# Two cross-attention and expert layers on eight cores: loads, statistics and queries of the first layer put in another order

## The chip, the cores and the metric

One Trainium2 chip, all eight of its cores, each running the same program on its own share of the data. The metric is the device time of the slowest core in microseconds (us). A core has five engines that run their own instruction streams and meet only at semaphores: PE (TensorE: matmuls), DVE (VectorE: reductions, element-wise work), ACT (ScalarE: activations, copies), POOL (GpSimd: element-wise work, here normalising rows), and SP (SyncE: here it only issues DMAs, in the order of its code). ACT issues a few DMAs too.

## The reference

Four residual blocks over x (4 batches of 512 rows of 128), with a context of 154 rows of 96 for each batch:

```python
x = x + xattn0(layernorm(x), ctx, ctx)     # 16 heads of 8, softmax over 154 keys
x = x + ffn0(layernorm(x))                 # 8 experts, each takes at most 256 of 2048 rows
x = x + xattn1(layernorm(x), ctx)          # 8 heads of 64
x = x + ffn1(layernorm(x))                 # 16 experts in 4 groups, best 4, plus a shared one
```

A core owns 256 of the 2048 rows. Whether a row finds room at its expert in ffn0 depends on every row before it, so each core computes the first attention for all four batches, and the rest for its own rows alone. The first attention is where this change lies.

## The kernel before, in words

The first attention of a core is 8 **jobs**, k = 0 to 7: job k is batch b = k // 2 and half of its heads (k % 2). A job has three kinds of work on PE. *Maxima*: 8 pairs of matmuls of 308 columns (`maximum`, L798), each reduced on DVE (L1267) to the largest score of each row. *Scores*: 10 tiles of 512 columns (`score`, L814), each exponentiated on ACT (L545). *Values*: 3 groups of 4 products with the values (`unit`, L827). The maxima of a job are turned on PE (`maxima_turn`, L852), negated and copied by ACT into `negm` (`negated`, L536), and sent by DMA into four rows of the stacked queries `asked` (`load_negated`, L359; for job 0 by ACT, L576), so that the score matmul subtracts them.

The order is written out by hand in **beats**. Beat t holds score t (10 to a job); the other work has offsets in the tables ahead of the build: `MAX_AT` (job k's maxima at 10k - 18 to 10k - 9, for job 2 at `THIRD_MAX_AT`, beats 5 to 12), `MAX_TURN` -7 and `MAX_OUT` -6 (job k's maxima turned at 10k - 7, negated at 10k - 6, so job 2's at beats 13 and 14), for job 0 `FIRST_TURN` at beat -8. Score 10k waits until the negated maxima of job k have landed.

Queries of batch 0 are made directly. For batches 1 to 3 the steps are: DVE takes the statistics of the rows (`stats`, L1210 to L1215, at `STATS_AT`), POOL takes a power and normalises four tiles (`rows_scaled`, L401 and L409), PE turns them (`turn_in`, L711, at `TURN_AT`), ACT copies them (`turned`, L490, at `TURNED_AT`), PE multiplies by the weights (`queries`, L739, at `QUERIES_AT`), ACT makes the high half in 16 bits (`query_high`, L494, at `HIGH_AT`) and DVE the low half (`query_low`, L1227, at `LOW_AT`; for batch 1 PE and ACT, L941 and L560, at `LOW1`). SP then writes the parts to HBM (`write_queries`, L339: two DMAs of the high half, one of the low) and reads them back stacked (`stack_queries`, L346: two DMAs). Keys go the same way once, for batches 1 to 3 (`stack_keys`, L363, four DMAs).

What decides the place of a transfer is the order of SP's code, in which each wait holds back all that stands behind it. `load_queries(b)` is both writes and the stack in one piece. The loop over the jobs issues, for job 1, the negated maxima, batch 2's queries and then `xr`, the 1 MB of turned input that the routing of ffn0 needs from beat 28 on; for job 2 the negated maxima, batch 3's queries and the first of four parts of late weights (596 KB each); and so on.

## Time and profile before

| | us |
|---|---|
| median of 3 runs | 159.16 (158.66 to 159.88) |
| profiled execution, whole time | 158.15 |
| its span on the slowest core (core 1) | 156.4 |
| spans of the other cores | 152.3 to 155.4 |
| PE busy on core 1 | 139.6 (89%) |
| DVE, ACT, POOL busy on core 1 | 107.5, 84.9, 34.9 |

The whole time is that of the slowest core with what lies around its span, 1.75 us here. A start time in a row is counted from the start of that core's span. Of the page's 40 slices PE is at 80% or more in most; the fourteenth, about 51 to 55 us, has it at 50 to 60%, the lowest after the first 12 us.

### The profile page before, as it was taken

Reading aid. Unit: us, or ns where it says so; the run is one execution under the profiler, and the core shown is the slowest. Engines: PE = TensorE matmul, PEld = TensorE weight load, DVE = VectorE, ACT = ScalarE, POOL = GpSimd, SP = SyncE. Lnnn points to the kernel's source line nnn. Section 1 sums busy time; section 2 is a strip of 40 time slices with the busy share of each in tenths; the row PEclk is TensorE's granted clock in tenths of the full one; section 3 lists DMA queues with packets and bytes.
Section 4 is the critical chain, followed back from the end, with each engine's and each line's share of the span. In section 5 each row is a group of like instructions: output and inputs, shape, how many; then the busy total and the mean of one; then the engine's idle time right before and its main releaser. Section 6 shows DMA issues by size and latency. Waiting matters only on the chain.

```text
span 156.4 us, 2669 instructions; the slowest of 8 cores (152.3 to 156.4 us)
## 1 busy us (share of the span) xinstructions
PE 139.6 (89%) x909; PEld 77.8 (50%) x909; DVE 107.5 (69%) x312; ACT 84.9 (54%) x186; POOL 34.9 (22%) x44
## 2 busy tenths in 40 slices
PE   6859968988898598989989999999999999999892
PEld 1523826633342143345444343223638689977791
DVE  5488696856985347498586797585666587354882
ACT  3438514575665256574475657877340569415920
POOL 5439980087910580000100000000000300001000
PEclk9999999999999879999999999999999999999999
DMA  4851215310258375005009004000000000000001
GB/s 88 221 189 21 81 29 117 113 48 0 69 144 234 131 221 161 33 0 162 0 2 302 17 3 123 0 6 0 0 0 0 4 0 0 0 4 2 0 0 34
DMA packets 7552, 10.01 MB, mean 64 GB/s; under 512 B 2060, under 2 KB 6148, under 8 KB 7412
## 3 DMA queue, kind: packets, MB, share of 16 engines
q1 hardware_dynamic: 6944, 9.33, 20.4%
q10 hardware_dynamic: 596, 0.53, 1.4%
q8 instruction: 7, 0.11, 0.3%
q14 instruction: 5, 0.04, 0.1%
HBM read 8.12 MB, written 1.67 MB: 63 GB/s over the span
## 4 chain that ended last, share of the span: by engine, by line
PE 64%; DVE 13%; DMA 9%; issue 4%; ACT 4%; POOL 3%; SPq 1%; DVEq 0%; POOLq 0%; ACTq 0%
PE banks L827 12%; PE banks L814 8%; PE banks L798 6%; DVE mx L1267 6%; DMA asked<-negm 4%; PE banks L730 4%; DMA xs<-x 3%; PE banks L1150 3%; PE banks L1085 3%; PE banks L1059 3%; PE banks L1179 2%; PE banks L750 2%; POOL xn L409 2%; PE banks L859 2%; PE banks L684 2%
## 5 line engine op out<-in xcount | busy, mean ns | idle before, releaser
L1267 DVE TENSOR_REDUCE mx<-banks 128x4 f32<-128x616 f32 x64 | 48.9, 795 | 21.1 <-PE banks L798 20.7
L545 ACT ACTIVATE pt<-banks 128x512 f32<-128x512 f32 x80 | 45.3, 594 | 24.1 <-PE banks L814 23.9
L814 PE MATMUL banks<-asked,keys 128*128 128x512 f16 x80 | 30.7, 388 | 3.8 <-DMA asked<-negm 2.5
L798 PE MATMUL banks<-keys,asked 128*128 128x308 f16 x128 | 27.6, 299 | 2.6 <-DVE mx L1267 2.5
L827 PE MATMUL banks<-pt,v 128*32 128x512 f32 x192 | 26.4, 623 | 0.3 <-DVE ao L1284 0.3
L814 PEld LDWEIGHTS banks<-asked,keys 128*128 128x128 f16 x80 | 8.1, 103 | 23.2 <-ACT pt L545 11.5
L798 PEld LDWEIGHTS banks<-keys,asked 128*128 128x128 f16 x128 | 11.8, 101 | 13.8 <-DVE mx L1267 5.4
L445 POOL TENSOR_TENSOR rstd<-ve,consts_f 128x2 f32<-128x2 f32 x3 | 2.2, 720 | 73.2 <-DVE ve L1215 56.9
L409 POOL TENSOR_SCALAR xn<-xs,mv,rstd 128x128 f32<-128x128 f32 x12 | 9.4, 794 | 0.3
L584 ACT ACTIVATE oT<-banks 128x512 f32<-128x512 f32 x8 | 4.8, 597 | 7.5 <-PE banks L827 7.5
L684 PE MATMUL banks<-zeros 128*128 128x512 bf16 x24 | 7.3, 441 | 1.2 <-DVE zeros L1230 1.2
L442 POOL TENSOR_SCALAR xr<-xr,w_first_s 128x2048 f32<-128x2048 f32 x1 | 5.4, 5446 | 9.1 <-DMA xr<-xT 9.1
L827 PEld LDWEIGHTS banks<-pt,v 128*32 128x32 f32 x192 | 3.9, 109 | 6.8 <-ACT pt L545 4.1
L401 POOL TENSOR_TENSOR rstd<-ve,consts_f 128x4 f32<-128x4 f32 x4 | 4.1, 1022 | 12.1 <-DVE ve L1215 12.0
L730 PEld LDWEIGHTS banks<-wvr,ctx_wide 112*128 112x128 f32 x48 | 5.8, 192 | 0.6 <-DVE xs L1361 0.5
L711 PE MATMUL banks<-consts_f,xn 128*128 128x128 f32 x16 | 3.3, 295 | 3.1 <-DVE xn L1222 1.9
L730 PE MATMUL banks<-wvr,ctx_wide 112*128 112x36 f32 x48 | 5.9, 272 | 0.1
L1210 DVE BATCH_NORM_STATS2 st<-xs 128x6 f32<-128x128 f32 x20 | 4.4, 278 | 2.0 <-DMA xs<-x 2.0
L1391 DVE TENSOR_TENSOR mxr<-banks,lnT 128x256 f32<-128x256 f32 x8 | 3.4, 422 | 2.4 <-PE banks L889 2.2
L859 PE MATMUL banks<-consts_f,oT 128*128 128x128 f32 x32 | 4.9, 276 | 0.1
L1278 DVE RECIPROCAL rec<-banks 128x32 f32<-128x32 f32 x8 | 2.8, 349 | 3.2 <-PE banks L859 3.2
L1024 PEld LDWEIGHTS banks<-w_late_s,mxr 128*128 128x128 f32 x32 | 4.0, 191 | 1.7 <-issue 1.7
(229 smaller groups left out, 223.1 us busy)
## 6 DMA issues: line engine op xcount, KB each, us to landing
w_late_s<-w_late SPq DMA_DIRECT2D x4, 596.0 KB, 4.3
q_parts<-qp SPq DMA_DIRECT2D x9, 128.0 KB, 2.3
asked<-q_parts SPq DMA_DIRECT2D x6, 192.0 KB, 3.0
xs<-x SPq DMA_DIRECT2D x4, 256.0 KB, 7.5
xr<-xT SPq DMA_DIRECT2D x1, 1024.0 KB, 7.2
consts_b<-const_b SPq DMA_DIRECT2D x1, 608.0 KB, 6.3
wkv<-w_kv SPq DMA_DIRECT2D x1, 451.5 KB
k_parts<-kp SPq DMA_DIRECT2D x3, 115.5 KB
```

Source lines behind the costliest of these rows:

```text
L409: g.tensor_scalar(xn[:, b, i, :], xs[:, t, :], mv[:, t, 0:1], rstd[:, t:t + 1], ALU.subtract, ALU.mult).then_inc(s["ln_xnp"], 1)
L442: g.tensor_scalar(xr[:], xr[:], bo0c, None, ALU.add).then_inc(s["xr_bias"], 1)
L545: a.activation(pt0[:, t % PT, :], ps[SCORES[t % 2]], ACT.Exp, scale=SCALE0).then_inc(s["a_exp"], 1)
L584: a.activation(oT[:, k % 2, :], ps[VALUES], ACT.Copy).then_inc(s["a_oT"], 1)
L684: mm(ps[bank], zeros[:, 0:P], zeros[:], start=True, stop=True)
L730: last = mm(ps[VALUES_BANK[b]][:, w * n:(w + 1) * n], ctx_wide[:, b, WINDOW_AT[w]:WINDOW_AT[w] + P], weights[:, WINDOWS[w][1]], start=True ...
L798: last = mm(ps[MAXIMA[t % 2] + r][:, 0:2 * NK], qst[:, b, g, i * P:(i + 1) * P], kst[:, key_at(b, g), r * 2 * NK:(r + 1) * 2 * NK], start= ...
L814: mm(ps[SCORES[t % 2]], kst[:, key_at(b, g), j * P:(j + 1) * P], qst[:, b, g, :], start=True, stop=True).then_inc(s["a_s"], 1)
L827: last = mm(ps[VALUES][c:c + VW, :], v0[:, k // 2, 2 * (k % 2) + g, 2 * ENTRY[j, z]:2 * ENTRY[j, z] + 2] .rearrange("p a w -> p (a w)"), p ...
L859: last = transpose(ps[VALUES][:, q * P:(q + 1) * P], oT[:, k % 2, q * P:(q + 1) * P], ident)
L1059: last = mm(ps[MAXIMA[n % 2] + r][:, 0:2 * NK], rows1[:, i * P:(i + 1) * P], folded[:, 2 * g + r], start=True, stop=True)
L1267: v.reduce_max(mx[:, k % 2, :, m % 2, m // 2].rearrange("p (r a) -> p r a", r=2), banks[:, at:at + 2, 0:2 * NK].rearrange("p r (a k) -> p ...
```

## The change: what it does

- The statistics of batch 2 move on DVE from beat 2 to beat -17, behind the second maximum of job 0. Those of batch 3 stay at beat 8.
- Batch 1's query product and high half move from beat -7 to -12, its low half from -4 to -10: ahead of the turning of job 0's maxima (-8) instead of behind it. The values of batch 1 move one beat ahead.
- Batch 2's turning, copy, query product, high and low half move two beats ahead (turn at beat 5, low half at beat 9).
- On SP, batch 1's parts are written between the stacking of the keys of heads 1 and 2; `xr` stands directly behind job 1's negated maxima; and job 2's and job 3's negated maxima stand ahead of the stacks of batch 2 and 3, which they stood behind.

```diff
-VALUES_AT = {(0, 0): -17, (0, 1): -16, (1, 0): -6, (1, 1): -5, (2, 0): 0, (2, 1): 1, (3, 0): 39, (3, 1): 40}
+VALUES_AT = {(0, 0): -17, (0, 1): -16, (1, 0): -7, (1, 1): -6, (2, 0): 0, (2, 1): 1, (3, 0): 39, (3, 1): 40}
...
-STATS_AT = {2: 2, 8: 3}
-DIRECT_LOW, LOW1, LOW1_OUT = 2, -4, -4
+STATS_AT = {-17: 2, 8: 3}
+DIRECT_LOW, LOW1, LOW1_OUT = 2, -10, -10
...
-TURN_AT, TURNED_AT = {-14: 1, 7: 2, 15: 3}, {-13: 1, 8: 2, 16: 3}
-QUERIES_AT, HIGH_AT, LOW_AT = {-7: 1, 9: 2, 17: 3}, {-7: 1, 10: 2, 18: 3}, {11: 2, 19: 3}
+TURN_AT, TURNED_AT = {-14: 1, 5: 2, 15: 3}, {-13: 1, 6: 2, 16: 3}
+QUERIES_AT, HIGH_AT, LOW_AT = {-12: 1, 7: 2, 17: 3}, {-12: 1, 8: 2, 18: 3}, {9: 2, 19: 3}
...
-            for a in range(GH):
-                stack_keys(a)
-            load_queries(1)
+            stack_keys(0)
+            stack_keys(1)
+            write_queries(1, 0)
+            write_queries(1, 1)
+            stack_keys(2)
+            stack_keys(3)
+            stack_queries(1)
             for k in range(JOBS):
                 if k:
                     load_negated(k)
-                if 0 < k < B - 1:
-                    load_queries(k + 1)
                 if k == 1:
                     sp.dma_start(xr[:], xT).then_inc(s["ld_xr"], 16)
+                if 1 < k < B:
+                    stack_queries(k)
+                if 0 < k < B - 1:
+                    write_queries(k + 1, 0)
+                    write_queries(k + 1, 1)
```

What it moves can be seen in the issue order of two engines. Lines of the changed kernel below the tables are numbered differently: SP's stay or fall by up to 5, PE's rise by 2.

On SP, before, from the stacking of the keys on: `asked<-negm` is a job's negated maxima, `q_parts<-qp` the writing of queries, `asked<-q_parts` the stacking.

```order
L363 DMA keys<-k_parts 24x12x154 x4
L339 DMA q_parts<-qp 16x8x512 x3
L346 DMA asked<-q_parts 96x2x512 x2
L359 DMA asked<-negm 4x8x128
L339 DMA q_parts<-qp 16x8x512 x3
L346 DMA asked<-q_parts 96x2x512 x2
L376 DMA xr<-xT 128x2048
L359 DMA asked<-negm 4x8x128
L339 DMA q_parts<-qp 16x8x512 x3
L346 DMA asked<-q_parts 96x2x512 x2
L379 DMA w_late_s<-w_late 128x1192
L359 DMA asked<-negm 4x8x128
```

The same piece of SP now:

```order
L358 DMA keys<-k_parts 24x12x154 x2
L339 DMA q_parts<-qp 16x8x512 x3
L358 DMA keys<-k_parts 24x12x154 x2
L346 DMA asked<-q_parts 96x2x512 x2
L354 DMA asked<-negm 4x8x128
L373 DMA xr<-xT 128x2048
L339 DMA q_parts<-qp 16x8x512 x3
L354 DMA asked<-negm 4x8x128
L346 DMA asked<-q_parts 96x2x512 x2
L339 DMA q_parts<-qp 16x8x512 x3
L381 DMA w_late_s<-w_late 128x1192
L354 DMA asked<-negm 4x8x128
```

The second `asked<-negm` (job 2's) had a stack and `xr` directly ahead of it; now the writes of batch 2 stand there, and `xr` has moved ahead of those.

On PE, before, between batch 1's turning (L711) and the first score: L852 turns job 0's maxima, L739 is batch 1's query product, L941 its low half, L730 the values.

```order
L711 MATMUL banks<-consts_f,xn 128x128 x4
L961 MATMUL banks<-blk,w_first_s 112x128
L798 MATMUL banks<-keys,asked 128x308 x10
L852 MATMUL banks<-consts_f,mx 32x128
L798 MATMUL banks<-keys,asked 128x308 x2
L739 MATMUL banks<-lnT,w_first_s 128x512
L798 MATMUL banks<-keys,asked 128x308 x2
L730 MATMUL banks<-wvr,ctx_wide 128x36 x8
L798 MATMUL banks<-keys,asked 128x308 x2
L941 MATMUL banks<-qp,minus 128x512
L798 MATMUL banks<-keys,asked 128x308 x4
```

The same piece of PE now:

```order
L713 MATMUL banks<-consts_f,xn 128x128 x4
L963 MATMUL banks<-blk,w_first_s 112x128
L800 MATMUL banks<-keys,asked 128x308 x4
L741 MATMUL banks<-lnT,w_first_s 128x512
L800 MATMUL banks<-keys,asked 128x308 x2
L943 MATMUL banks<-qp,minus 128x512
L800 MATMUL banks<-keys,asked 128x308 x4
L854 MATMUL banks<-consts_f,mx 32x128
L800 MATMUL banks<-keys,asked 128x308 x2
L732 MATMUL banks<-wvr,ctx_wide 128x36 x4
L800 MATMUL banks<-keys,asked 128x308 x2
L732 MATMUL banks<-wvr,ctx_wide 128x36 x4
```

The query product and its low half have passed the turning of job 0's maxima, and the values are in two halves with a maximum between.

## Rows read from the trace of the kernel before

**Rows 1.** The cores: span and mean granted clock.

```profile
core 1: 156.4 us, clock 0.988
...
core 5: 155.4 us, clock 0.987
```

**Rows 2.** Core 1, SP's queue in time: start, issuing time, line, transfer.

```profile
32.49 0.71 SPq L359 DMA_DIRECT2D asked<-negm  x1
39.07 3.58 SPq L339 DMA_DIRECT2D q_parts<-qp  x3
44.37 0.81 SPq L346 DMA_DIRECT2D asked<-q_parts  x2
45.22 0.45 SPq L376 DMA_DIRECT2D xr<-xT  x1
45.79 0.70 SPq L359 DMA_DIRECT2D asked<-negm  x1
```

**Rows 3.** Core 1, around beat 20: ACT, PE and POOL in time.

```profile
44.59 0.25 ACT L536 ACTIVATE negm<-banks 32x128 f16<-32x128 f32 x1
...
52.57 5.45 POOL L442 TENSOR_SCALAR xr<-xr,w_first_s 128x2048 f32<-128x2048 f32 x1 [9.08 <-DMA xr<-xT]
52.62 0.39 PE L814 MATMUL banks<-asked,keys 128*128 128x512 f16 x1 [2.46 <-DMA asked<-negm]
```

**Rows 4.** Core 4, waits of PE: us in total, times, longest.

```profile
PE banks L814 <- DMA asked<-negm: 1.0, 1, 1.0
```

**Rows 5.** Core 5, PE: scores of beats 20 and 24.

```profile
53.24 0.39 PE L814 MATMUL banks<-asked,keys 128*128 128x512 f16 x1 [2.52 <-DMA asked<-negm]
...
56.82 0.38 PE L814 MATMUL banks<-asked,keys 128*128 128x512 f16 x1
```

**Rows 6.** Core 1, PE: scores of beats 24, 30 and 34.

```profile
57.78 0.38 PE L814 MATMUL banks<-asked,keys 128*128 128x512 f16 x1
...
64.37 0.39 PE L814 MATMUL banks<-asked,keys 128*128 128x512 f16 x1
...
68.46 0.38 PE L814 MATMUL banks<-asked,keys 128*128 128x512 f16 x1
```

**Rows 7.** Core 1, one window: busy by engine, granted clock, DMA.

```profile
53.00:58.00 5.00, 5.00 (x27) 1.89 (x25) 2.67 (x4) 2.79 (x5) 5.00 (x1) 0.66 0.45 126
```

**Rows 8.** Core 1, beats 2 to 14: DVE, POOL and PE in time.

```profile
30.17 0.86 DVE L1210 BATCH_NORM_STATS2 st<-xs 128x6 f32<-128x128 f32 x4
...
31.80 1.04 POOL L401 TENSOR_TENSOR rstd<-ve,consts_f 128x4 f32<-128x4 f32 x1 [8.98 <-DVE ve L1215]
32.94 3.12 POOL L409 TENSOR_SCALAR xn<-xs,mv,rstd 128x128 f32<-128x128 f32 x4
...
41.36 0.74 DVE L1227 SCALAR_TENSOR_TENSOR qp<-banks,w_first_s,qp 128x512 f16<-128x512 f32 x1
...
43.68 0.38 PE L814 MATMUL banks<-asked,keys 128*128 128x512 f16 x1
```

**Rows 9.** Core 1, waits of PE from 26 to 62 us.

```profile
PE banks L711 <- POOL xn L409: 0.9, 2, 0.4
```

**Rows 10.** Core 1, before the first score: DVE, PE and ACT's queue.

```profile
17.46 0.80 DVE L1267 TENSOR_REDUCE mx<-banks 128x4 f32<-128x616 f32 x1 [0.87 <-PE banks L798]
18.55 5.28 DVE L1267 TENSOR_REDUCE mx<-banks 128x4 f32<-128x616 f32 x7 [0.28 <-PE banks L798]
...
22.82 1.02 PE L739 MATMUL banks<-lnT,w_first_s 128*128 128x512 f32 x2
...
23.05 1.09 ACTq L576 DMA_DIRECT2D asked<-negm  x1
...
27.47 0.38 PE L814 MATMUL banks<-asked,keys 128*128 128x512 f16 x1
```

**Rows 11.** The page's DMA issues: KB each, median us from issue to landing.

```profile
q_parts<-qp SPq DMA_DIRECT2D x9, 128.0 KB, 2.3
asked<-q_parts SPq DMA_DIRECT2D x6, 192.0 KB, 3.0
```

More of the change, by code:

```diff
@@ L347, in stack_queries @@
                         .then_inc(s[f"q_st{2 * b + h}"], 16)
-            def load_queries(b):
-                write_queries(b, 0)
-                write_queries(b, 1)
-                stack_queries(b)
             def load_negated(k):
```

## The prediction

> **What bounds the kernel now.** I read the spans of the cores first: the slowest is core 1 at 156.4 us, then core 5 at 155.4 [rows 1]. On both, PE is busy nine tenths of the time, so what counts is where PE stands still. In the list of PE's waits the longest one inside the first attention is the score of beat 20, which waits for the negated maxima of job 2: 2.46 us on core 1, 2.52 on core 5, 1.0 on core 4 [rows 3 to 5]. The reader is to see in SP's queue why. ACT had negated them at 44.59 plus 0.25, so 44.84. SP, however, was still behind the writing of batch 2's queries; it issued their stack at 44.37, `xr` at 45.22, and the negated maxima, 8 KB, only at 45.79 [rows 2]. POOL starts on `xr` at 52.57 and PE on the score at 52.62 [rows 3]: the small transfer landed when the 1 MB ahead of it had. PE had ended its work at 50.16 (52.62 less 2.46).
>
> The DMA page of the Trainium skill (DMA: Bandwidth & Descriptors, "Queues, rings and completion order") says that each DMA engine takes the descriptors of one issuing engine's ring in order. By that rule the maxima had to sit behind `xr`, and this trace agrees, with 52.62 against 52.57.
>
> After that stall core 1 has a half-speed stretch: the window from 53 to 58 us shows a granted clock of 0.66, a mean of stretches at 2.4 and 1.2 GHz [rows 7]. From beat 20 to beat 24 it takes 5.16 us (52.62 to 57.78), where core 5, after a wait as long, takes 3.58 (53.24 to 56.82) [rows 3, 5, 6]. So the slow clock costs core 1 another 1.58. From beat 24 to the end the two cores agree: 156.4 less 57.78 is 98.6, 155.4 less 56.82 is 98.6. What is won before beat 24 should therefore reach the end whole.
>
> **The wait of beat 20.** Now SP issues job 1's negated maxima, then `xr`, then waits for batch 2's halves, writes them, and takes job 2's maxima. `xr` goes out at about 33 (32.49 plus 0.71, less a little) and needs, as before, 7.35 us (45.22 to 52.57), so it is done by 40.5. The writes of batch 2 wait behind it in the rings; the last is issued when the low half is ready, near 40, and lands at 40 + 0.6 + 2.3 = 42.9 at the latest [rows 11]. Job 2's maxima are negated near 44, find SP idle and nothing ahead of them. Their own flight is not measured alone: below it is bounded by nothing longer than the 2.3 of a 128 KB write, above by the 4.4 us in which job 0's, issued at 23.05, had landed for a score at 27.47 that shows no wait [rows 10]. So they land at 46.3 to 48.8, and beat 20 comes at 49.3 or later (below). The wait goes whole: 2.46 on core 1, 2.52 on core 5, 1.0 on core 4. The slow stretch goes with it, since PE no longer stands still there: 1.58 on core 1 alone. If it stays, it costs the same 1.58.
>
> Some comes back. After the stall DVE and ACT had caught up, and beats 20 to 24 ran in 3.58. The four beats 30 to 34 take 4.09 (64.37 to 68.46) [rows 6], but hold a turned logit tile and the routing of batch 0 as well. I take 0.2 back, between 0 and 0.5.
>
> **Beats 2 to 14.** Before, DVE took batch 2's statistics at 30.17, POOL followed from 31.80 to 36.06, and PE, which had the turning of these rows at beat 7, stood 0.9 us in two gaps for them [rows 8, 9]. POOL had idled 8.98 us for those statistics, since 22.82; with them there early it does its 4.3 us of work from 23 to 27, and the turning at beat 5 finds its input. It needs job 1's negation (ACT, near 32.2, beat 4), which is due just then. The gap is gone, yet DVE is next: from the first maximum of job 2, near 32, it has 8 maxima at 0.755 (5.28 / 7, [rows 10]), batch 3's statistics (1.5, as batch 2's take from 30.17 to POOL's start) and the low half (0.74): 8.3 us without a gap, and PE delivers its second to fourth maximum late, since the turning, four value products and the query product stand between. Laying the pieces one behind the other I get the eighth maximum done at 42.1 and beat 14 at 43.0, against 43.68 [rows 8]. So 0.7 is gained by beat 14, of which about 0.3 comes from before the first score. Bounds: 1.5 (the 0.9, the 0.3 and what DVE may win) and -0.65 (next part, if nothing of it is won back).
>
> **Before the first score.** Batch 2's statistics, 1.5 us, now stand between the second and third maximum of job 0. DVE idled there 0.87 and 0.28 [rows 10], so 0.35 is left over. The query product (1.02) and the low half are pushed between maxima that DVE paces at 0.755 while PE needs about 0.3 for each; with two pairs of banks I put that at 0.3. So job 0's maxima turn 0.65 later and are sent at 23.7 instead of 23.05. What lies between the turning and the first score has lost the same query product and low half, so PE comes to beat 0 at 27.2 instead of 27.47. With a flight of 2.3 to 4.4 us the maxima land at 26.0 to 28.1: no wait at the likelier end, 0.9 at the other.
>
> The keys of heads 2 and 3 and the stack of batch 1 go out behind the writes: last write near 24.7, landed at 27.0, stack issued at 27.2, landed at 30.2 [rows 11], for a use near 31.7. No cost; if batch 1's low half came 1.5 us later there would be one. The later weights keep their distance from the negated maxima of job 3, which SP now issues ahead of the stack of batch 3. POOL's 5.45 us on `xr` moves to about 43, where nothing waits for it until beat 28.
>
> **The sum.** Beat 14 0.7 earlier, the wait gone, 0.2 given back. Core 1: 156.4 - 0.7 - 2.46 - 1.58 + 0.2 = 151.9. Core 5: 155.4 - 0.7 - 2.52 + 0.2 = 152.4. Core 5 is then the slowest, 4.0 below core 1 before. The profiled execution would be 158.15 - 4.0 = 154.15. The median of the runs lies 1.0 above that execution, so 159.16 - 4.0 = 155.2 us. One thing in this is not firm: whether the slow stretch was in the runs that gave the median. Without it the slowest core gains 3.0, and the median would be 156.2.
>
> **Rivals.**
>
> A: *only the waits, no more.* Beats 2 to 14 gain nothing, or the maxima of job 0 come late by up to 0.9, and no slow stretch was there to win. Then the gain is 2.52 - 0.2 - (0 to 0.65), 1.7 to 2.3: 156.9 to 157.5. For it: DVE is nearly full in both versions. Against: the 0.9 of PE's gaps.
>
> B: *a new wait at beat 22.* The stack of batch 2 now goes behind job 2's negated maxima. Issued near 44.5 to 45.3, with 3.0 to land, it arrives at 48.3; job 4's first maximum is at about 51. If that transfer takes 2.7 us more than the median it decides. Priced at 1.5, the time is 156.7.
>
> C: *slower.* By the ring order rule of the same section of the Trainium skill, whatever stands behind `xr` waits for it, and it now stands ahead of batch 2's writes. As a mechanism of this kernel: if `xr` and the writes drag so that the stack of batch 2 starts only after another 7.35, it lands at 45.3 + 7.35 + 3.0 = 55.6 instead of 48.3, PE stands at beat 22 from 51 to 55.6, 4.6 us, which with another slow stretch (1.58) takes back the 4.0 and adds 2.2: 161.3. It decides from a landing at 55 on. Against it: `xr` goes out twelve microseconds before that stack.
>
> D: *more.* DVE finds its maxima sooner than I laid them out, beat 14 gains 1.5 and nothing is given back: 154.2.
>
> E: *it does not do what it says.* Job 2's maxima fly longer than 5.3 us even alone, so PE waits at beat 20 still. Job 0's flight of at most 4.4 speaks against it. Price: half of the wait, 156.5.
>
> **How the numbers follow.** Forecast 155.2: 0.60. A 0.14, B 0.05, E 0.04, C 0.03, D 0.14. The range takes in D with half a microsecond below, and A, B, E up to 157.2: 153.7 to 157.2. About 1% (1.6 us) is what a measurement here can tell from no change; faster by more means under 157.57. All of the forecast, D, B, E and most of A lie there: 0.90 faster, 0.07 same, 0.03 slower.
>
> **What would show it.** In the trace of the changed kernel: beat 20's score without a wait for `asked<-negm`, at 49 to 50 us on core 1 or wherever its beat 14 plus 6.5 falls; `xr` issued near 33; no wait of PE's L711 for POOL at batch 2's turning; beat 0 within 0.3 of before; beat 24 to the end again 98.6; granted clock near 1.0 from 50 to 58 on all cores. Wrong would make it: a wait at beat 0, 5, 10 or 22 for a DMA of `asked`, DVE without a gap through beat 14 that ends later than 43, or another slow stretch.

## The result: 154.25 us after 158.91

| | before | after |
|---|---|---|
| median of the runs, us | 158.91 (158.52 to 159.88, 4 runs) | 154.25 (154.01 to 154.54, 4 runs) |
| ratio, 95% interval | | 0.9716 (0.9683 to 0.9748) |
| profiled execution, whole time | 158.15 | 154.54 |
| its slowest core's span | 156.4 (core 1) | 152.7 (core 2) |

The forecast was 155.2, in a range of 153.7 to 157.2. The time lies in the range, 0.95 below the forecast. The ratios leave out executions that took over 1.5% longer than the kernel's fastest or in which one die ran over 1% longer than the other at a lower clock; the medians below leave out only the three of 172 us and more.

The profile of the changed kernel, its cores first: span, and mean granted clock.

```profile
core 1: 152.3 us, clock 1.000
core 2: 152.7 us, clock 0.998
...
core 5: 152.1 us, clock 0.998
```

The other five span 150.9 to 152.3, and no core has a clock below 0.998, where cores 1 and 5 stood at 0.988 and 0.987 before [rows 1].

The waits of PE on core 2 between 13 and 62 us (the engine and line that wait, for whom: us in total, times, longest):

```profile
PE banks L800 <- DVE mx L1269: 2.4, 3, 1.0
PE banks L854 <- DVE mx L1269: 0.6, 1, 0.6
PE banks L943 <- ACT qp L496: 0.5, 1, 0.5
...
```

The four waits left out are for ACT, 0.2 to 0.4 each. There is no DMA in the list, and none on any other core in that stretch: the 2.46 us for `asked<-negm` [rows 3] are gone. SP's queue says why (issue start, time in the queue):

```profile
33.35 0.69 SPq L354 DMA_DIRECT2D asked<-negm  x1
34.09 0.44 SPq L373 DMA_DIRECT2D xr<-xT  x1
37.73 3.87 SPq L339 DMA_DIRECT2D q_parts<-qp  x3
45.37 0.69 SPq L354 DMA_DIRECT2D asked<-negm  x1
46.11 0.93 SPq L346 DMA_DIRECT2D asked<-q_parts  x2
```

`xr` now goes out 11 us before job 2's negated maxima, not 0.57 us before them [rows 2]. PE, core 2: the first maximum, the low half of batch 1's queries, the turning of job 0's maxima, and the scores of beats 0, 14, 20 and 24.

```profile
14.76 0.43 PE L800 MATMUL banks<-keys,asked 128*128 128x308 f16 x2
...
22.68 0.39 PE L943 MATMUL banks<-qp,minus 128*128 128x512 f16 x1 [0.52 <-ACT qp L496]
...
24.23 0.29 PE L854 MATMUL banks<-consts_f,mx 128*32 128x128 f32 x1 [0.63 <-DVE mx L1269]
...
28.33 0.38 PE L816 MATMUL banks<-asked,keys 128*128 128x512 f16 x1
...
44.19 0.38 PE L816 MATMUL banks<-asked,keys 128*128 128x512 f16 x1
...
50.60 0.39 PE L816 MATMUL banks<-asked,keys 128*128 128x512 f16 x1
...
54.17 0.38 PE L816 MATMUL banks<-asked,keys 128*128 128x512 f16 x1
```

In these two profiles a core's first maximum starts anywhere between 12.8 and 14.8 us. To compare kernels and cores, each time below is therefore counted from the core's own first maximum: core 2's beat 14 is at 44.19 less 14.76, 29.43. Counted in that way the cores of before agree to 0.02 wherever they neither wait for a DMA nor lose their clock, and a term of the forecast is a difference of two columns. A *slow-clock stretch* is a piece of time in which the granted clock is half of full, 1.2 GHz instead of 2.4. A profile shows each one; for a run without a profile a core counts as having one when its mean granted clock is below 0.992.

| from the first maximum, us | job 0's turning | beat 0 | beat 14 | beat 20 | beat 24 |
|---|---|---|---|---|---|
| before, core 1 | 7.82 | 12.85 | 29.06 | 38.00 | 43.16 |
| before, core 5 | 7.82 | 14.52 | 30.74 | 39.74 | 43.31 |
| before, the other six | 7.82 | 12.85 | 29.07 | 36.6 to 38.3 | 40.2 to 41.9 |
| after, core 1 | 9.24 | 13.34 | 29.19 | 35.60 | 39.17 |
| after, core 5 | 9.36 | 13.47 | 29.30 | 35.72 | 39.29 |
| after, the other six | 9.3 to 9.7 | 13.4 to 13.8 | 29.2 to 29.6 | 35.6 to 36.0 | 39.2 to 39.6 |

Core 1 against core 1, column by column: the changed kernel is 0.49 **late** at beat 0 and still 0.13 late at beat 14. It wins 2.53 at the wait (8.94 to 6.41 from beat 14 to 20) and 1.58 in the slow-clock stretch (5.16 to 3.57 from beat 20 to 24). From beat 24 to the end both take 98.6. Together that is -3.99, and its spans differ by 4.1. The slowest core of after is core 2, whose first maximum starts last of the eight (14.76) and which loses 0.37 by beat 14. The early part, in which a gain of 0.7 was forecast, lost.

### The profile page after: what moved, and what is told of

Same layout as the page of the kernel before. It is cut to its first block, busy times and chain, and to the rows that moved or that the text cites. A ratio compares the mean times of both kernels' runs of the same rounds, so it can differ in the third digit from the quotient of the medians.

```text
span 152.7 us, 2667 instructions; the slowest of 8 cores (150.9 to 152.7 us)
## 1 busy us (share of the span) xinstructions
PE 138.7 (91%) x907; PEld 78.0 (51%) x909; DVE 108.2 (71%) x312; ACT 84.7 (55%) x186; POOL 34.9 (23%) x44
## 3 DMA queue, kind: packets, MB, share of 16 engines
HBM read 8.12 MB, written 1.67 MB: 64 GB/s over the span
## 4 chain that ended last, share of the span: by engine, by line
PE 69%; DVE 14%; ACT 6%; issue 5%; DMA 3%; POOL 1%; SPq 0%; DVEq 0%; ACTq 0%; POOLq 0%
PE banks L829 14%; PE banks L816 10%; PE banks L800 8%; DVE mx L1269 6%; PE banks L732 3%; DMA xs<-x 3%; PE banks L1152 3%; PE banks L1087 3%; PE banks L1061 3%; ACT pt L547 3%; PE banks L1181 2%; PE banks L752 2%; PE banks L861 2%; DVE ve L1217 2%; PE banks L741 2%
## 5 line engine op out<-in xcount | busy, mean ns | idle before, releaser
L1269 DVE TENSOR_REDUCE mx<-banks 128x4 f32<-128x616 f32 x64 | 49.5, 824 | 16.6 <-PE banks L800 16.4
L800 PE MATMUL banks<-keys,asked 128*128 128x308 f16 x128 | 26.9, 295 | 3.2 <-DVE mx L1269 3.0
L829 PE MATMUL banks<-pt,v 128*32 128x512 f32 x192 | 25.6, 604 | 0.3 <-DVE ao L1286 0.3
L686 PEld LDWEIGHTS banks<-zeros 128*128 128x128 bf16 x24 | 2.8, 120 | 4.4 <-issue 2.2
```

Of the source, the lines that this page charges most:

```text
L686: mm(ps[bank], zeros[:, 0:P], zeros[:], start=True, stop=True)
L800: last = mm(ps[MAXIMA[t % 2] + r][:, 0:2 * NK], qst[:, b, g, i * P:(i + 1) * P], kst[:, key_at(b, g), r * 2 * NK:(r + 1) * 2 * NK], start= ...
L829: last = mm(ps[VALUES][c:c + VW, :], v0[:, k // 2, 2 * (k % 2) + g, 2 * ENTRY[j, z]:2 * ENTRY[j, z] + 2] .rearrange("p a w -> p (a w)"), p ...
L1269: v.reduce_max(mx[:, k % 2, :, m % 2, m // 2].rearrange("p (r a) -> p r a", r=2), banks[:, at:at + 2, 0:2 * NK].rearrange("p r (a k) -> p ...
```

## The experiments

Twelve kernels ran. Each started from before, from after, or from the kernel named in its text, as its diff says, and each ratio is against before on the same chip. Times marked "from the first maximum" are read as in the table above.

**Only the order of SP.** Before with SP's code of after, tables as before.

```diff
-            for a in range(GH):
-                stack_keys(a)
-            load_queries(1)
+            stack_keys(0)
+            stack_keys(1)
+            write_queries(1, 0)
+            write_queries(1, 1)
+            stack_keys(2)
+            stack_keys(3)
+            stack_queries(1)
             for k in range(JOBS):
...
-                if 0 < k < B - 1:
-                    load_queries(k + 1)
                 if k == 1:
                     sp.dma_start(xr[:], xT).then_inc(s["ld_xr"], 16)
+                if 1 < k < B:
+                    stack_queries(k)
...
```

> The kernel before with the changed order on SP alone; the tables of beats stay as before. Times are counted from the first maximum on PE, where before has beat 0 at 12.85, beat 14 at 29.07 and the changed kernel 13.3 to 13.8 and 29.2 to 29.6. Theory (the order of the transfers is the whole gain): beat 14 stays at 29.07, beat 20 follows after 6.4 with no wait for the negated maxima, 35.5, so this is as fast as the full change or 0.3 us faster: 153.9 to 154.3. Rival (the tables are needed, since batch 2's halves come two beats later here and hold SP back): a wait of 0.5 to 1.5 us is left at beat 20, 155 to 156.

Measured: 154.74 us (154.12 to 156.76), ratio 0.9686 (0.9607 to 0.9764). From the first maximum: turning 7.82, beat 0 12.85, beat 14 29.07, beat 20 35.48, all but the last as before. So the order of SP alone brings what the whole change brings; beat 24 comes at 39.06, sooner than in the changed kernel. One cost of its own is visible. The waits of PE on core 1 hold a new one, for the stack of batch 1's queries, whose two writes now stand between the stacks of the keys:

```profile
PE banks L800 <- DMA asked<-q_parts: 0.5, 1, 0.5
PE banks L713 <- POOL xn L411: 0.4, 1, 0.4
```

On the eight cores it is 0.2 to 0.9, at beats 4 to 6. By beat 14 it is absorbed, since PE then stands less for POOL's rows at batch 2's turning (0.4 here, 0.9 before [rows 9]).

**Only the tables.** After with SP's code of before.

```diff
...
-                if k == 1:
-                    sp.dma_start(xr[:], xT).then_inc(s["ld_xr"], 16)
-                if 1 < k < B:
-                    stack_queries(k)
                 if 0 < k < B - 1:
-                    write_queries(k + 1, 0)
-                    write_queries(k + 1, 1)
+                    load_queries(k + 1)
+                if k == 1:
+                    sp.dma_start(xr[:], xT).then_inc(s["ld_xr"], 16)
```

> The changed kernel with SP's order of before. Theory (transfer order is the gain, the tables only bring the halves of batch 2 forward): job 2's negated maxima still stand behind the stack and the 1 MB, which itself goes out about 1 us sooner; PE waits 0.5 to 1.5 us at beat 20 and beat 14 is 0.3 later than before, so 156.5 to 158. Rival (the tables carry the gain, the earlier halves free SP in time): no wait at beat 20, 154.3.

Measured: 155.81 us (154.59 to 157.0), ratio 0.974 (0.966 to 0.9821). The early part is that of after: turning 9.24 to 9.67, beat 0 13.34 to 13.77, beat 14 29.2 to 29.6. The wait of beat 20 is nearly gone although SP's order is the old one. It is left on six cores, at 0.2 to 0.8; the longest, on core 6:

```profile
PE banks L814 <- DMA asked<-negm: 0.8, 1, 0.8
```

With batch 2's halves ready two beats sooner, SP gets through their writes and sends `xr` sooner: on core 6 at 29.45 from the first maximum, where before has it at 30.64. Job 2's maxima behind it land nearly in time. The kernel is faster than was expected of it. So neither half of the change is needed for most of the gain: with either of them alone the large transfer is over, or nearly, when beat 20 wants the small one.

**Only xr.** Before with two statements exchanged.

```diff
-                if 0 < k < B - 1:
-                    load_queries(k + 1)
                 if k == 1:
                     sp.dma_start(xr[:], xT).then_inc(s["ld_xr"], 16)
+                if 0 < k < B - 1:
+                    load_queries(k + 1)
```

> The kernel before with one line moved: the 1 MB of xr goes out ahead of batch 2's queries; the negated maxima of jobs 2 and 3 stay behind the stacks. Theory (only the 1 MB matters, the 384 KB stack is short): negated maxima issued near 45.2, landed by 48.5, no wait at beat 20; as fast as e1, 153.9 to 154.5. Rival (the stack matters too): 0.5 to 1 us of wait is left, 155.

Measured: 155.54 us (154.25 to 155.54, 3 runs), ratio 0.9722 (0.9641 to 0.9803). SP's queue on core 1:

```profile
33.64 0.46 SPq L374 DMA_DIRECT2D xr<-xT  x1
39.47 3.58 SPq L339 DMA_DIRECT2D q_parts<-qp  x3
44.75 0.81 SPq L346 DMA_DIRECT2D asked<-q_parts  x2
45.68 0.69 SPq L359 DMA_DIRECT2D asked<-negm  x1
```

The maxima still stand behind the stack and are issued at 45.68, against 45.79 before [rows 2]; counted from the first maximum that is 0.5 sooner, too little for a wait of 2.46. The 1 MB is gone from ahead of them, and PE waits for no DMA: beat 20 at 35.48 from the first maximum on the cores without a slow-clock stretch, beat 24 at 39.06. This is the plainest proof of what held beat 20. The median is above the 153.9 to 154.5 that was expected: 4 of the 24 cores have a slow-clock stretch, in the profile cores 2 and 4, both of them ahead of beat 0 (from 11.19 and 22.30 us). Of the three edits to SP's order it is the one that gave the gain; sending the maxima ahead of the stack added nothing that beat 20 shows.

**Twice the bytes ahead of the maxima.** The opposite direction: before, with the 1 MB sent twice. The second copy goes to a buffer that is free then, and DVE's first use of that buffer waits for it (not shown below). A milder form, 0.5 MB more into a buffer of its own, did not fit in SBUF and never ran.

```diff
                     sp.dma_start(xr[:], xT).then_inc(s["ld_xr"], 16)
+                    sp.dma_start(mxr[:].rearrange("p e n -> p (e n)"), xT).then_inc(s["ld_more"], 16)
```

> The kernel before with xr's 1 MB loaded a second time right behind it, into a tile that is only used from beat 69 on: twice the bytes ahead of job 2's negated maxima. Theory (they wait in the ring for all bytes ahead of them): PE's wait at beat 20 grows by 6.5 to 7.5 us on every core, from 1.0 to 2.7 to 7.5 to 10, and the time to 165 to 168. Rival (the wait comes from the late issue on SP, or from the negation): it grows only by the 0.45 of one more issue, 159.5.

Measured: 163.26 us, one run. The waits at beat 20 on cores 0 and 2, the longest and the shortest of the eight:

```profile
PE banks L815 <- DMA asked<-negm: 6.7, 1, 6.7
```

```profile
PE banks L815 <- DMA asked<-negm: 3.7, 1, 3.7
```

Core by core that is 1.0 to 5.4 us more than in before, 3.3 in the mean, one profile against one. The wait grows with the bytes ahead, on all eight cores, but by less than the 7.35 us that one copy of `xr` takes there, and less than was expected; how the two copies share the engines was not taken apart. Every core has a slow-clock stretch after the wait.

So much for the wait. The early part, in which the forecast was off, is taken apart by the kernels that follow.

**POOL's clearing held back.** After, with POOL's clearing of `v` (2304 words a row) made to wait for the statistics of batch 2.

```diff
+            pool.wait_ge(s["ln_ve0"], 3)
             g.memset(v0[:, 1:].rearrange("p b g e w -> p (b g e w)").bitcast(U32), 0).then_inc(s["filled"], 1)
```

> The changed kernel with one wait added on POOL: its clearing of the values' tile waits until DVE has ended batch 2's statistics. In the changed kernel the last instruction of these statistics, 4 numbers a row, lasts 2.1 to 2.5 us and ends with that clearing; elsewhere it lasts 0.17. Theory (DVE and POOL keep each other out of a shared way into SBUF, and the clearing holds it): it falls to 0.2 to 0.5, job 0's maxima turn about 1.0 us sooner than the changed kernel's 9.2 to 9.7 after the first maximum, beat 0 comes at 12.5 to 12.9, the time is 153.3 to 153.8. Rival (the query product on PE is what delays the turning): the instruction gets short but the turning stays at 9.2 or later.

Measured: 153.78 us (153.59 to 153.84), ratio 0.9636 (0.9567 to 0.9705). What to look at is one small instruction of DVE, the last of the statistics: it adds the epsilon to four numbers a row. In after, DVE on core 2 has (start, us)

```profile
17.95 2.31 DVE L1217 TENSOR_SCALAR ve<-mv 128x4 f32<-128x4 f32 x1
```

and POOL beside it

```profile
18.22 2.02 POOL L426 MEMSET v<- 128x2304 uint32 x1
20.30 2.65 POOL L428 MEMSET asked<- 32x3072 uint32 x1
```

The addition lasts until 20.26, the clearing until 20.24. PE's next maxima stand for the one that DVE holds behind it:

```profile
20.34 0.70 PE L800 MATMUL banks<-keys,asked 128*128 128x308 f16 x4 [1.04 <-DVE mx L1269]
```

With the clearing held back, the same two instructions on core 2 are

```profile
17.73 0.17 DVE L1218 TENSOR_SCALAR ve<-mv 128x4 f32<-128x4 f32 x1
```

```profile
17.96 2.02 POOL L427 MEMSET v<- 128x2304 uint32 x1
```

The addition takes 0.17 here (0.17 to 0.56 on the eight cores, against 2.07 to 2.49 in after). PE's gap of 1.04 is gone, the turning comes at 8.93 from the first maximum (8.84 on core 5) instead of 9.24 to 9.66, beat 0 at 13.03 (12.94) instead of 13.3 to 13.8, and beat 14 at 28.9 (28.8). That is 0.3 to 0.7 sooner, where 1.0 was expected: something else delays the turning too.

**The addition in another form.** After, with the epsilon added from a constant tile by a tensor-tensor addition, for batch 2 alone; POOL's clearing stays where it was.

```diff
+                if first == 2 * QT:
+                    tt(ve[:, at], mv[:, at, 1], eps[:], ALU.add).then_inc(s[f"ln_ve{k}"], 1)
+                else:
                     ts(ve[:, at], mv[:, at, 1], EPS, None, ALU.add).then_inc(s[f"ln_ve{k}"], 1)
```

> The changed kernel with one instruction of another form: where the statistics of batch 2 end with an addition of a constant to 4 numbers a row (a tensor with a scalar, 2.1 to 2.5 us beside POOL's clearing), they now add a tensor of constants. POOL is not held back. Theory (it is the form of the instruction that needs the way that POOL's clearing holds; a form with two inputs from SBUF does not need it beside a clearing, which reads nothing): it lasts under 0.3, the turning of job 0's maxima comes at 8.9 after the first maximum as with the clearing moved (e4), beat 0 at 13.0, time 153.7. Rival (DVE is shut out of SBUF by the clearing whatever its form): still 2 us or more, turning at 9.2 to 9.7, time 154.2.

Measured: 154.03 us (153.73 to 155.21, 6 runs), ratio 0.9722 (0.9653 to 0.9791). DVE and POOL on core 2:

```profile
17.45 0.24 DVE L1219 TENSOR_TENSOR ve<-mv,eps 128x4 f32<-128x4 f32 x1
```

```profile
17.61 2.02 POOL L427 MEMSET v<- 128x2304 uint32 x1
```

The clearing starts while the addition is under way (17.61, before 17.45 plus 0.24) and does not hold it. Turning 8.93, beat 0 13.03, beat 14 28.87, beat 24 38.86: the same as with the clearing held back. Two edits with nothing in common but this pair of instructions give the same times here, so it is the pair that cost the 0.3 to 0.7, and the form of DVE's instruction is enough to undo it. The kernel's whole time does not show it: its ratio is that of after (0.9716). 3 of its 48 cores have a slow-clock stretch, the one in the profile (core 1, from 10.78 us) ahead of the first maximum, where nothing differs from after but the filling of the constant tile. The Trainium skill (SBUF — State Buffer, "Who interferes with whom") says that `tensor_scalar` can use both of DVE's port pairs, one of which is GpSimd's, and that whoever issues first gets the shared pair for a whole instruction, while a tensor-tensor operation contends only with GpSimd's reads. A clearing reads nothing, and both kernels agree with that much. Who issued first cannot be read from the starts: in after DVE's record begins 0.27 ahead of the clearing's (17.95 and 18.22), and it is DVE that is held.

**Batch 1's queries back behind the turning.** After, with the query product and high half at beat -7, the low half at -4 and the values at -6, -5, as before.

```diff
-DIRECT_LOW, LOW1, LOW1_OUT = 2, -10, -10
+DIRECT_LOW, LOW1, LOW1_OUT = 2, -4, -4
...
-QUERIES_AT, HIGH_AT, LOW_AT = {-12: 1, 7: 2, 17: 3}, {-12: 1, 8: 2, 18: 3}, {9: 2, 19: 3}
+QUERIES_AT, HIGH_AT, LOW_AT = {-7: 1, 7: 2, 17: 3}, {-7: 1, 8: 2, 18: 3}, {9: 2, 19: 3}
```

> The changed kernel with batch 1's query product, halves and values at their old beats (behind the turning of job 0's maxima); all else as changed. Theory (the product and the wait of its low half for ACT cost DVE two gaps ahead of the turning, about 0.9 us): the turning comes at 8.3 to 8.7 after the first maximum instead of 9.2 to 9.7; beat 0 gains less, since the work stands behind it again, 13.2 to 13.5, and beat 14 stays near 29.2. On the clock: before had the half-speed stretch on 24 of 56 cores in its runs, the changed kernel on 0 of 32. If PE's light load between beats -13 and -8 brings it, it comes back here on 2 or more of 32, and the median goes to 154.5 to 155.5; rival: only the wait of beat 20 brought it, none here, 154.2.

Measured: 156.58 us (155.94 to 157.24), ratio 0.9895 (0.9826 to 0.9963), against 0.9716 for after: slower by some 2.3 us. Something else took over. The windows of core 2, PE's busy time first (PE, PEld, DVE, ACT, POOL, then granted clock, DMA share, GB/s):

```profile
14.00:19.00 5.00, 3.61 (x31) 3.29 (x31) 4.72 (x13) 2.63 (x8) 4.88 (x7) 1.00 0.22 63
19.00:26.00 7.00, 6.32 (x21) 2.58 (x19) 4.88 (x7) 0.95 (x2) 6.82 (x7) 0.51 0.13 29
```

The same two of after, core 2:

```profile
14.00:19.00 5.00, 4.94 (x38) 3.82 (x37) 4.46 (x15) 3.52 (x10) 4.82 (x8) 1.00 0.26 71
19.00:26.00 7.00, 4.81 (x33) 2.92 (x31) 5.82 (x10) 2.40 (x5) 6.76 (x6) 1.00 0.30 73
```

The granted clock is 0.51 from 19 us on: PE ran at 1.2 GHz, not 2.4, after a stretch in which it was busy 3.6 of 5 us (after: 4.9 of 5). 25 of the 32 cores of its four runs have such a stretch, none of the 32 of after. One of them ahead of beat 0 makes beat 0 come 1.67 later (core 5 of before, 14.52 against 12.85). Cores without one have beat 0 at 13.84 to 13.97, no sooner than after. So as long as DVE's long addition is there, moving the query product back brings nothing even on these: the turning stands at 8.8 or later. And the early query product does something else: it keeps PE at work.

**The same, with PE kept at work.** The kernel just told, with one product of zeros, 512 columns wide, added at each of the beats -13 to -9.

```diff
+                if -13 <= beat <= -9:
+                    pe.wait_ge(s["qd_low2"], 1)
+                    stay_awake(SCORES[0], 1)
```

> The kernel of e6 (batch 1's query product back behind the turning; half-speed stretches on 25 of 32 cores in its runs) with one product of zeros of 512 columns at each of beats -13 to -9, 0.22 us each at full clock, into a bank that is free then. It computes nothing that is used. Theory (PE's light load ahead of the turning brings the stretch, and in the changed kernel the query product fills it): at most 4 of 32 core records at 0.99 or below, and the median at 154.0 to 154.8 instead of 156.6. Rival (what brings it lies elsewhere, as in the order behind the turning): 15 or more of 32, median 156 to 157.

Measured: 155.41 us (155.4 to 156.5, 3 runs), ratio 0.9813 (0.967 to 0.9955). 2 of their 24 cores have a slow-clock stretch, where the kernel without the zeros has 25 of 32. In the window from 19 to 26 us core 1 has

```profile
19.00:26.00 7.00, 6.62 (x42) 3.80 (x39) 5.42 (x8) 1.48 (x5) 6.82 (x7) 1.00 0.17 36
```

So it was PE's idling that let the clock fall. The time is still above the 154.0 to 154.8 that was expected. The turning is at 8.8 to 9.0: without the query product the long addition costs 1.0 to 1.2 there. Beat 14 is still at 29.9 to 30.6, behind after's 29.2 to 29.6, because PE waits 0.3 to 0.8 at beats 4 to 6 for the stack of batch 1's queries, which now come late. The early query product is worth having in this combination for that reason as well.

**Batch 2's statistics behind the turning.** After, with the statistics at beat -6.

```diff
-STATS_AT = {-17: 2, 8: 3}
+STATS_AT = {-6: 2, 8: 3}
```

> The changed kernel with batch 2's statistics at beat -6, where DVE waits for PE's values and POOL has ended its clearings. Theory (the statistics cost 0.8 us where they stand, half of it behind the clearing): turning at 8.6 to 8.9 after the first maximum, beat 0 at 12.6 to 13.0, beat 14 at 28.5 to 28.9, time 153.4 to 153.8. Rival (DVE is as full there): what is won ahead of the turning is lost behind it, beat 0 at 13.4, time 154.2.

Measured: 158.4 us (158.06 to 158.56, 11 runs), ratio 1.0043 (1.0009 to 1.0076). The turning comes at 8.93, as in the two kernels that keep the statistics at -17 but mend the addition. So the statistics themselves cost the turning nothing. But at -6 the statistics delay a maximum for which PE stands, 1.65 us on every core, on core 1 from 25.57 to 27.22:

```profile
27.22 0.65 PE L800 MATMUL banks<-keys,asked 128*128 128x308 f16 x2 [1.65 <-DVE mx L1269]
```

Beat 0 is at 14.04 or later, 1.0 behind the two kernels that mend the addition, and then the clock falls. Core 1:

```profile
20.00:27.00 7.00, 4.43 (x33) 2.89 (x31) 5.74 (x16) 2.13 (x5) 2.02 (x2) 1.00 0.36 89
27.00:38.00 11.00, 10.73 (x43) 6.66 (x47) 4.24 (x7) 4.92 (x11) 5.79 (x12) 0.53 0.19 50
```

48 of 88 cores have such a stretch, in the profile five of eight, of 6.8 to 10.2 us, behind a gap that was the same on all eight. Beat 14 is at 29.9 on the cores without one and at up to 33.8 on those with the longest.

**Batch 2's statistics where they were.** After, with the statistics at beat 2 as before, and the turning still two beats ahead.

```diff
-STATS_AT = {-17: 2, 8: 3}
+STATS_AT = {2: 2, 8: 3}
```

> The changed kernel with batch 2's statistics back at beat 2. Theory (the early statistics are what lets the turning at beat 5 find its input; they cost 0.5 us ahead of the first score): beat 0 at 13.0 after the first maximum instead of 13.3 to 13.8, then PE stands 2.5 to 4 us at beat 5 for POOL, beat 14 at 30.5 to 32 instead of 29.2 to 29.6, time 155.5 to 157. Rival (DVE paces beats 5 to 14 anyhow and absorbs it): beat 14 at 29.5 or less.

Measured: 159.04 us, one run, where 155.5 to 157 was expected. PE waits for POOL's rows at the turning (core 2):

```profile
PE banks L713 <- POOL xn L411: 2.4, 4, 1.4
```

All eight cores have a slow-clock stretch after it, and beat 14 comes at 33.7 to 34.7 from the first maximum. On core 2 that is 5.5 behind the kernel with the addition in another form, which has the same turning and beat 0. PE's waits for POOL are 2.4 of it, and the slow clock is the likeliest cause of the rest. The earlier turning of batch 2 pays only with the early statistics; the two belong together.

**The statistics early, and nothing else of the tables.** Before, with SP's order of after, the statistics at -17, and POOL's clearing held back.

```diff
-STATS_AT = {2: 2, 8: 3}
+STATS_AT = {-17: 2, 8: 3}
...
+            pool.wait_ge(s["ln_ve0"], 3)
             g.memset(v0[:, 1:].rearrange("p b g e w -> p (b g e w)").bitcast(U32), 0).then_inc(s["filled"], 1)
```

> The kernel before with the changed order on SP and batch 2's statistics at beat -17 with POOL's clearing behind them (as in e4); all queries at their old beats. Theory (most of what the tables win in beats 0 to 14 is POOL's gap, and the statistics alone cost nothing ahead of the turning): turning at 7.8 to 8.0, beat 0 at 12.85 to 13.0, beat 14 at 28.2 to 28.7, time 153.5 to 154 unless the half-speed stretch returns; since DVE waits there without the query product, I expect it on 5 or more of 32 cores, and the median then at 154.5 to 156. Rival (the queries' move is needed for the gain): beat 14 stays at 29.0.

Measured: 153.42 us (153.31 to 153.98), ratio 0.966 (0.9581 to 0.9739). Turning 7.82, beat 0 12.85, exactly as before: the statistics between the second and the third maximum cost nothing at all. This settles how after's early part splits. From 7.82 to 8.93 is the query product and low half ahead of the turning, 1.11; from there to after's 9.2 to 9.7 is the long addition, 0.3 to 0.7 on top (alone it costs 1.0 to 1.2, as told, so that each covers a part of the other). A slow-clock stretch was expected on 5 or more of 32 cores, since the query product is not early here either; there are 2. Beat 14 is at 28.0 to 28.8: the gap before batch 2's turning is gone, and what spreads the cores is the wait for the stack, here on core 4:

```profile
PE banks L801 <- DMA asked<-q_parts: 1.0, 1, 1.0
```

**And the stacks of the keys first.** The kernel just told, with SP's four stacks of keys ahead of the writes again.

```diff
-            stack_keys(0)
-            stack_keys(1)
+            for a in range(GH):
+                stack_keys(a)
             write_queries(1, 0)
             write_queries(1, 1)
-            stack_keys(2)
-            stack_keys(3)
```

> The kernel of e11 with all four stackings of keys back ahead of batch 1's writes on SP. In e11 PE stood 0.3 to 1.1 us at beat 5 for the stack of batch 1, which SP issued behind the writes and the last two stackings of keys. Theory (each transfer behind those writes delays that stack by its own time): the stack is issued 0.5 to 1.0 us sooner, the wait at beat 5 is 0 to 0.3, beat 14 comes at 27.6 to 27.9 after the first maximum on every core instead of 28.0 to 28.8, the time is 152.8 to 153.3: the fastest of all here. Rival (DVE paces these beats): beat 14 stays at 28.0 or later, 153.4.

Measured: 153.18 us (152.46 to 153.94, 6 runs), ratio 0.9634 (0.9588 to 0.968), the lowest median of all: its interval lies just below after's (0.9683 to 0.9748), though after with the clearing held back has the same ratio (0.9636). PE's waits on core 0 from 13 to 62 us begin with these and hold no DMA:

```profile
PE banks L799 <- DVE mx L1268: 2.1, 6, 0.4
PE banks L874 <- ACT aoT L588: 0.4, 1, 0.4
```

On seven cores beat 14 comes at 27.7 to 27.9 and beat 24 at 37.7 to 37.9, 1.5 to 1.7 before after's. The median is only 1.1 below after's, because here PE still loses its clock early on some cores: 5 of 48 have a slow-clock stretch, core 3 in the profile, whose beat 0 comes at 14.52 and beat 14 at 29.32.

```profile
20.00:26.00 6.00, 5.18 (x21) 2.87 (x21) 4.36 (x6) 0.95 (x2) 5.82 (x5) 0.72 0.31 62
```

The two runs without a stretch on any core are 152.46 and 152.47.

## Why the prediction was right in its sum and wrong in a step

**The wait of beat 20: right.** 2.46 was to go on core 1, and nothing to take its place; 8.94 became 6.41 from beat 14 to 20. The cause, the 1 MB ahead on SP's queue, stands on three kernels: with it alone taken away the wait is gone, doubled the wait grows, and with it sent 1.2 us sooner (only the tables) at most 0.8 is left. The ring order that the prediction takes from the DMA page of the Trainium skill agrees with the direction of all three; why the second copy added 3.3 and not 7.35 stays open.

**The slow stretch after it: right, and too small.** 1.58 was to go on core 1, and went. The wait does not bring the stretch every time: in the profile of before core 2 stood longest at beat 20, 2.75, and kept its clock. The window of after, core 2:

```profile
53.00:58.00 5.00, 4.79 (x34) 2.46 (x32) 3.61 (x7) 3.34 (x8) 0.00 (x0) 1.00 0.55 159
```

shows 1.00 where there was 0.66 [rows 7]. But the prediction read a single profile and took the stretch for a matter of core 1 after the wait. In the runs of before beside the first four experiments 24 of 56 cores have one; with SP's order alone 5 of 32, in after 0 of 32. The prediction left open whether the runs that gave the median had it. They very likely did: in 36 of the 37 runs of before that stand beside the experiments, the slowest core is one with a clock below 0.992. And before's core 5 had one as well, an early one, which the prediction did not look for though [rows 1] gives its clock as 0.987:

```profile
20.00:26.00 6.00, 5.45 (x26) 3.39 (x26) 3.58 (x5) 0.95 (x2) 1.60 (x1) 0.72 0.32 69
```

That is why core 5, forecast at 152.4, came to 152.1 although its first maximum started 0.7 later and its early part lost. Slow stretches in the other runs of before are also the likeliest reason that the medians differ by 4.66 where the two profiled executions differ by 3.6. In the median of those 37 runs the slowest core spans 156.9 us, and the slowest core with a clock of 0.992 or more 154.5; the slowest core of after's four runs spans 152.2 to 152.7. Read so, the clock is about half of the gain, 2.4 us; that is an estimate from spans, not an experiment. That the early query product guards after against early stretches was no part of the prediction. With it 0 of 32 cores have one, without it 25 of 32, with zeros in its place 2 of 24. It is needed only beside the long addition: the kernel with the early statistics alone, in which both are gone, has 2 of 32.

**Before the first score: wrong.** This is the step that failed. It said: the turning of job 0's maxima 0.65 later, and beat 0 0.27 sooner. Measured: the turning 1.4 to 1.8 later, beat 0 0.5 to 0.9 later (the cores without a stretch before). Two of its terms failed.

- The statistics were put at 0.35, as 1.5 us of work less DVE's idle time. Without POOL's clearing beside them they cost 0 (turning at 7.82): on core 1 of the kernel with the statistics alone DVE goes on to the next maximum 1.3 us later, not 1.5, which the idle 0.87 and 0.28 nearly cover, and the next eight then take 5.93 without a gap instead of 0.80 and 5.28. With it, one addition of four numbers took 2.3 us instead of 0.17, and the turning lost 0.3 to 0.7. The trace of before had a hint: the same instruction of batch 1, on core 1, beside a clearing from 11.26 to 12.96.

```profile
12.42 0.66 DVE L1215 TENSOR_SCALAR ve<-mv 128x4 f32<-128x4 f32 x1
```

  0.66 for what takes 0.17 at beat 2 should have led to a look at what POOL does at the new place: in before it clears from 18.09 to 22.81, and the new place of the addition is at 18.
- The query product and low half were put at 0.3, since DVE paces the maxima. They cost 1.11. PE stands 0.52 for ACT's high half (the row of L943 above), DVE runs out of maxima twice (0.55 and 0.34 on core 2), and what it loses there it cannot make up.

That less work between the turning and beat 0 gives something back was right: 5.03 us from one to the other became 4.10. It was counted on a turning that was forecast too early.

**Beats 0 to 14: right.** 0.4 of the 0.7 was to come from here; 16.21 became 15.85, 0.36. The term "0.7 gained by beat 14" came out as 0.1 to 0.5 lost, inside its bounds of 1.5 and -0.65, on the side of the lower one, which was drawn for just this case.

**Given back at beats 20 to 24: wrong, by 0.2.** The term was put at 0.2 and came out as 0. Before and after take 3.58 there without a slow stretch, with a wait ahead of it or not. That DVE and ACT caught up during the stall had bought nothing.

**Beat 24 to the end: right.** 98.5 to 98.6 on every core of both kernels.

**Transfers: right.** No wait at beats 0, 5, 10 or 22, so the rivals of a new wait (B, C) and of maxima that fly long anyway (E) fall. Batch 2's stack was issued at 46.11, 0.8 to 1.6 later than forecast, and not waited for. The stack of batch 1 was said to cost nothing. In after that holds, since its queries are early; in the kernels with SP's order and late queries PE waits 0.2 to 1.0 for it, by the keys' stacks that were split around the writes: with these in one piece ahead of the writes the wait is gone.

On core 1 the terms were -0.7 (came out +0.1), -2.46 (-2.53), -1.58 (-1.58) and +0.2 (0): -4.5 forecast, -4.0 measured. The profiled execution was to be 154.15 and took 154.54. The median came out lower than forecast all the same, since the forecast added 1.0 for the distance from that execution to the median, and in after the median lies 0.29 below it. The sum was right within a microsecond because the loss before the first score and the stretches that were not seen stand on opposite sides. That much of it is luck.

## What to carry to other kernels

A transfer waits for what was issued ahead of it on its queue, so look at the largest one in front of the late one: here exchanging two statements brought nearly all of the whole change's gain (ratios 0.9722 and 0.9716). When work is moved to a place where another engine is busy, look at what that engine does there, not only at whether the moved work finds room; a tiny instruction can inherit the length of its neighbour. And before taking idle time of PE for harmless, count how many cores of several runs show a lowered clock behind it.

## What the runs showed that was not expected

- A tensor-scalar addition of 4 elements a row took 2.07 to 2.49 us on DVE beside a clearing by POOL of 2304 words a row (2.02 us); 0.17 alone, and 0.24 as a tensor-tensor addition with the clearing starting during it.
- A slow-clock stretch (granted clock 0.5 of full, so 1.2 GHz) followed gaps of PE shorter than the wait of beat 20, and not always: one of 1.65 us, the same on all eight cores, was followed on five by stretches of 6.8 to 10.2 us and on three by none. The shortest, 3.4 us, cost 1.58 or 1.67, and nothing of that came back by the end.
- 1.3 us of work put among DVE's reductions cost nothing at a place where DVE idled 0.87 and 0.28 us; 1.4 us of work put on PE there, with a half by ACT in between, cost 1.1.
